# A two-layer graph network: the spherical products are formed in layer 0's edge loop and stored in place of in layer 1's

**Profiler page.** How to read it: one execution, slowest core, us unless ns; L and a number is a source line. 1 busy time by engine, 2 the same in 40 slices (tenths; PEclk the granted TensorE clock), 3 DMA queues, 4 the chain that set the end, 5 groups by cost and what they waited for, 6 DMA issues and landing times. The chain is left out here.

```text
span 4619.4 us, 79707 instructions
## 1 busy us (share of the span) xinstructions
PE 3161.8 (68%) x16868; PEld 1973.1 (43%) x16868; DVE 2870.6 (62%) x5241; ACT 1957.4 (42%) x3808; POOL 2190.5 (47%) x2274
## 2 busy tenths in 40 slices
PE   0013666666666666663359999999999999947884
PEld 0001554445454544442124444444444444426663
DVE  6566787778787887779943333333333333357776
ACT  0411444444444444442024444444444444436662
POOL 0003676667676776661035555555555555510001
PEclk9567888888888898887789999999999999979997
DMA  1844333433433443331146665666666656625662
GB/s 54 327 149 127 115 113 110 114 114 114 115 113 111 116 117 114 110 111 29 66 137 178 181 184 175 182 177 181 179 180 183 176 179 180 183 83 165 185 186 65
DMA packets 440627, 655.47 MB, mean 142 GB/s; under 512 B 81381, under 2 KB 294943, under 8 KB 440578
## 3 DMA queue, kind: packets, MB, share of 16 engines
q1 hardware_dynamic: 305410, 319.26, 24.0%
q0 software_dynamic: 98304, 268.57, 20.1%
q10 hardware_dynamic: 36864, 67.13, 3.8%
HBM read 530.01 MB, written 124.50 MB: 142 GB/s over the span
## 5 line engine op out<-in xcount | busy, mean ns | idle before, releaser
L662 POOL DMA_INDIRECT l_G<-rows_d,l_sidx x1024 | 1159.4, 1132 | 518.8 <-issue 288.4
L1059 POOL DMA_INDIRECT l_G<-rows_d,l_sidx x1024 | 969.9, 947 | 760.3 <-issue 323.8
L686 PE MATMUL l_A<-ident,l_G 128*128 128x128 f32 x1024 | 195.0, 321 | 614.9 <-DVE l_oht L820 503.4
L1267 DVE TENSOR_SCALAR l_oht<-l_lo,mine_bc 128x512 bf16<-128x512 bf16 x256 | 96.4, 377 | 786.5 <-DMA l_sh<-sh_d 716.4
L1198 ACT ACTIVATE l_h<-l_H,l_cols 128x512 f32<-128x512 f32 x512 | 348.5, 681 | 460.1 <-remote 270.5
L730 PE MATMUL l_accp<-l_we,l_ohe 128*128 128x256 f32 x2048 | 517.1, 398 | 0.0
L686 PEld LDWEIGHTS l_A<-ident,l_G 128*128 128x128 f32 x1024 | 126.9, 159 | 712.2 <-issue 371.6
L730 PEld LDWEIGHTS l_accp<-l_we,l_ohe 128*128 128x128 f32 x2048 | 398.4, 206 | 48.4
L758 ACT ACTIVATE l_e<-l_A 128x512 f32<-128x512 f32 x256 | 152.9, 597 | 586.3 <-remote 298.6
L1414 PE MATMUL ag_accp<-ag_msg,ag_pick 128*128 128x128 f32 x2048 | 294.9, 288 | 135.6 <-DVE ag_msg L1469 94.2
L878 DVE TENSOR_TENSOR l_we<-l_we,l_G 128x512 f32<-128x512 f32 x256 | 175.1, 684 | 272.5 <-issue 234.8
(11 more groups left out here) (189 smaller groups left out, 6459.8 us busy)
## 6 DMA issues: line engine op xcount, KB each, us to landing
msg_d<-l_msg ACTq DMA_DIRECT2D x256, 256.0 KB
ag_msg<-msg_d SPq DMA_DIRECT2D x256, 256.0 KB, 2.8
l_G<-rows_d,l_sidx POOLq DMA_INDIRECT x2048
l_lo<-mark_d SPq DMA_DIRECT2D x256, 128.0 KB
l_lo<-code_d SPq DMA_DIRECT2D x256, 128.0 KB
l_fd<-dst_d SPq DMA_DIRECT2D x256, 96.0 KB
l_pd<-dst_d SPq DMA_DIRECT2D x256, 96.0 KB
l_ea<-ea_d SPq DMA_DIRECT2D x256, 96.0 KB
```

The costliest lines, as they stand in the source:

```text
L662: nc.gpsimd.indirect_dma_start(out=G[:, s, j, :], out_offset=None, in_=rows_d[0][:, :], in_offset=bass.IndirectOffsetOnAxis(ap=sidx[:, hal ...
L686: nc.tensor.matmul(av[:, j, :], G[:, s, j, 0:C], ident[:, :], is_transpose=True, start=(j == 0), stop=False, skip_group_check=True)
L1059: nc.gpsimd.indirect_dma_start(out=G[:, s, j, :], out_offset=None, in_=rows_d[1][:, :], in_offset=bass.IndirectOffsetOnAxis(ap=sidx[:, hal ...
```

**Timings so far.**

- time, median of 3 (lowest to highest): 4634.78 us (4622.68 to 4641.87)
- the profiled execution: time, span: 4621.27 us, 4619.4 us
- layer 0 edge loop, 800 to 1900 us of the span: 167 items, 6.6 us each; VectorE busy 883.46, TensorE 723.59, ScalarE 487.00 us; granted clock 0.88, DMA engines 0.40
- layer 1 edge loop, 2600 to 3800 us of the span: 178 items, 6.74 us each; TensorE busy 1117.30, ScalarE 566.62, VectorE 460.73 us; granted clock 0.99, DMA engines 0.61

**Task.**

```python
# layer 0
a = f_src[src] + f_dst[dst];  e = where(a >= 0, a, 0.2 * a)
sa = exp(e - segment_max(e)[dst]) / segment_sum(...)[dst]
rst = segment_sum(f_v[src] * sa, dst)
# layer 1
h = silu(silu(edge_attr @ fc1 + b1) @ fc2 + b2)
scale = h @ fc3 + b3
msg = silu(x_src @ W_node * scale + edge_sh @ W_sh)
alpha = softmax(attention network of x_src, x_dst, edge_attr, axis=0)
agg = segment_sum(msg * mean of alpha over heads, dst)
```

**Patch.** Layer 0's loop also loads the 16 attributes of each item (two transfers), forms the eight products on TensorE, copies them out of PSUM on ScalarE and stores them to DRAM, 256 KB an item. Layer 1's loop drops the two attribute transfers and the products, loads the stored 256 KB, and adds them from SBUF. The distribution of `W_sh` into bfloat16 parts moves to the start of layer 0's block too. `H`, idle in that stage, lends the room for the new buffers, and layer 0 takes the one free PSUM bank.

```diff
         ea_d = dram("ea_d", [3 * EA, EP], BF16)
         sh_d = dram("sh_d", [3 * SH, EP], BF16)
         msg_d = dram("msg_d", [NI, P, TJ * C], F32)
+        sph_d = dram("sph_d", [NI, P, TJ * C], F32)
 
 
         ident = sb("ident", [P, P], F32)
...
@@ -599,10 +600,24 @@
                 oh_e = sb("l0_ohe", [P, 2, TJ, P], F32, st)
                 we_t = sb("l0_we", [P, 2, TJ, 2 * C], F32, st)
                 rest_of = sb("l0_rest_of", [P, R], F32, st)
+                spare = H[:, :, :].rearrange("p n c -> p (n c)")
+                sph_t = spare[:, 0:R * IT].rearrange("p (k e) -> p k e", e=IT)
+                sh_t = spare[0:4 * SH, R * IT:R * IT + U * IT // 2].bitcast(BF16).rearrange("p (k e) -> p k e", e=IT)
+                room = spare[:, R * IT + U * IT // 2:NBT * C]
+                w_sh_t = room[0:4 * SH, 0:C].bitcast(BF16).rearrange("p (k c) -> p k c", c=C)
+                small, small_rest = (room[0:SH, k * C:(k + 1) * C] for k in (1, 2))
+                small_cut = room[0:SH, 6 * C // 2:9 * C // 2].bitcast(BF16).rearrange("p (m c) -> p m c", c=C)
                 A = [ps(f"l0_A{k}", [P, IT], F32, st) for k in range(2)]
                 W = [ps(f"l0_W{k}", [P, TJ, C], F32, st) for k in range(2)]
                 OH = ps("l0_OH", [P, TJ, P], F32, st)
                 accp = [ps(f"l0_accp{k}", [P, IT], F32, st) for k in range(2)]
+                SPH = ps("l0_SPH", [P, TJ, C], F32, st)
+                s_small = sem("l0_small_loaded", st)
+                s_cut = sem("l0_small_cut", st)
...
@@ -638,9 +653,12 @@
                             if after(i, U):
                                 hold(sp, sp_passed,
                                      (a_ready, i - U + 1),
-                                     (top_ready, i - U + 1))
+                                     (top_ready, i - U + 1),
+                                     (sph_ready, i - U + 1))
                             sp.dma_start(lo_t[:, s, 0:IT], mark_d[bass.ds(off, IT)].partition_broadcast(P)).then_inc(ld[s], 16)
                             sp.dma_start(fd_t[:, s, :], dst_d[0][bass.ds(row, P), :]).then_inc(ld[s], 16)
+                            sp.dma_start(sh_t[0:3 * SH, s, :], sh_d[:, bass.ds(off, IT)]).then_inc(ld[s], 16)
+                            sp.dma_start(sh_t[3 * SH:4 * SH, s, :], sh_d[0:SH, bass.ds(off, IT)]).then_inc(ld[s], 16)
 
                         def step(lap, u):
                             rows(lap, u, 0)
...
@@ -669,6 +687,23 @@
 
                     @block.tensor
                     def _(pe):
+                        pe.wait_ge(s_cut, 5)
+                        pe.wait_ge(s_placed, 16 * 6)
+
+                        def attributes(lap, u, d):
+
+                            i, s, lp = item(lap, u, d)
+                            if not exists(i, NI):
+                                return
+                            sv = sh_t[:, s, :].rearrange("p (j e) -> p j e", j=TJ)
+                            pe.wait_ge(ld[s], 64 * (lp + 1))
+                            if after(i, 1):
+                                pe.wait_ge(sph_copied, i)
+                            for j in range(TJ):
+                                nc.tensor.matmul(SPH[:, j, :], sv[0:3 * SH, j, :], w_sh_t[0:3 * SH, 0, :], start=True, stop=False)
+                                last = nc.tensor.matmul(SPH[:, j, :], sv[:, j, :], w_sh_t[:, 1, :], start=False, stop=True)
+                            last.then_inc(sph_ready, 1)
+
                         def front(lap, u, d):
                             i, s, lp = item(lap, u, d)
                             if not exists(i, NI):
...
@@ -733,17 +768,47 @@
 
                         def step(lap, u):
                             front(lap, u, 2)
+                            attributes(lap, u, 0)
                             turn(lap, u, 0)
                             collect(lap, u, -1)
                         run_items(pe, step)
 
                     @block.scalar
                     def _(act):
+                        act.dma_start(small, w_sh).then_inc(s_small, 16)
+                        act.wait_ge(s_cut, 5)
+                        for half, parts in enumerate(((0, 0, 0), (1, 1, None, 2))):
+                            for group, m in enumerate(parts):
+                                if m is not None:
+                                    act.dma_start(w_sh_t[group * SH:(group + 1) * SH, half, :],
+                                                  small_cut[:, m, :]).then_inc(s_placed, 16)
+
+                        def lay(lap, u, d):
+
+                            i, s, lp = item(lap, u, d)
+                            if not exists(i, NI):
+                                return
+                            g, gl = ring(s, lp)
+                            act.wait_ge(sph_ready, i + 1)
+                            if after(i, R):
+                                act.wait_ge(kept[g], 16 * gl)
+                            nc.scalar.activation(sph_t[:, g, :], SPH[:, :, :].rearrange("p j c -> p (j c)"),
+                                                 ACT.Copy).then_inc(sph_copied, 1)
+
+                        def keep(lap, u, d):
+                            i, s, lp = item(lap, u, d)
+                            if not exists(i, NI):
+                                return
+                            g, gl = ring(s, lp)
+                            act.wait_ge(sph_copied, i + 1)
+                            act.dma_start(sph_d[bass.ds(i, 1), :, :].rearrange("a p c -> (a p) c"),
+                                          sph_t[:, g, :]).then_inc(kept[g], 16)
+
                         def whose(lap, u, d):
                             i, s, lp = item(lap, u, d)
                             if not exists(i, NI):
                                 return
-                            act.wait_ge(ld[s], 32 * (lp + 1))
+                            act.wait_ge(ld[s], 64 * (lp + 1))
                             if after(i, 2):
                                 act.wait_ge(oht_ready, i - 1)
                             nc.scalar.activation(who_t[:, s % 2, :], lo_t[:, s, 0:IT], ACT.Abs).then_inc(who_ready, 1)
...
@@ -797,14 +862,27 @@
                             bring(lap, u, 2)
                             weights(lap, u, 0)
                             onehots(lap, u, 0)
+                            lay(lap, u, 0)
                             whose(lap, u, 4)
+                            keep(lap, u, 0)
                         run_items(act, step)
+                        for k in range(R):
+                            act.wait_ge(kept[k], 16 * (NI // R))
 
                     @block.vector
                     def _(dve):
                         for t, v in ((acc0, 0.0), (q_t[:, :, :], 0.0), (lo_t[:, :, IT:IT + 2], -FAR)):
                             nc.vector.memset(t, v).then_inc(zeroed, 1)
                         dve.wait_ge(zeroed, 3)
+                        nc.vector.memset(w_sh_t, 0.0).then_inc(s_cut, 1)
+                        dve.wait_ge(s_small, 16)
+                        nc.vector.tensor_copy(small_cut[:, 0, :], small).then_inc(s_cut, 1)
+                        dve.wait_ge(s_cut, 2)
+                        nc.vector.tensor_tensor(small_rest, small, small_cut[:, 0, :], ALU.subtract).then_inc(s_cut, 1)
+                        dve.wait_ge(s_cut, 3)
+                        nc.vector.tensor_copy(small_cut[:, 1, :], small_rest).then_inc(s_cut, 1)
+                        dve.wait_ge(s_cut, 4)
+                        nc.vector.tensor_tensor(small_cut[:, 2, :], small_rest, small_cut[:, 1, :], ALU.subtract).then_inc(s_cut, 1)
 
                         def onehot(lap, u, d):
 
...
@@ -1021,16 +1097,26 @@
                             if after(i, U):
                                 hold(sp, sp_passed,
                                      (a1p, i - U + 1),
-                                     (h1p, i - U + 1),
-                                     (sh_ready, i - U + 1))
+                                     (h1p, i - U + 1))
                             sp.dma_start(lo_t[:, s, :], code_d[bass.ds(off, IT)].partition_broadcast(P)).then_inc(ld[s], 16)
                             sp.dma_start(pd_t[:, s, :], dst_d[1][bass.ds(row, P), :]).then_inc(ld[s], 16)
-                            for t, d, n in ((ea_t, ea_d, EA), (sh_t, sh_d, SH)):
-                                sp.dma_start(t[0:3 * n, s, :], d[:, bass.ds(off, IT)]).then_inc(ld[s], 16)
-                                sp.dma_start(t[3 * n:4 * n, s, :], d[0:n, bass.ds(off, IT)]).then_inc(ld[s], 16)
+                            sp.dma_start(ea_t[0:3 * EA, s, :], ea_d[:, bass.ds(off, IT)]).then_inc(ld[s], 16)
+                            sp.dma_start(ea_t[3 * EA:4 * EA, s, :], ea_d[0:EA, bass.ds(off, IT)]).then_inc(ld[s], 16)
+
+                        def products(lap, u, d):
+
+                            i, s, lp = item(lap, u, d)
+                            if not exists(i, NI):
+                                return
```

(61 more changed lines are left out.)

**Predicted.** Layer 1 was taken as paced by SyncE, layer 0 by VectorE together with the chain from one-hot to weighing. 4635 - 120 (layer 1) + 100 (layer 0) gave about 4615 us, range 4515 to 4730.

**After the run.** The edit cost 0.7% of the run time.

| | before | changed |
|---|---|---|
| time, median of 11 runs | 4627.73 us | 4658.86 us |
| ratio to before, 95% interval | | 1.007 (1.0051 to 1.009) |
| profiled execution, span | 4619.4 us | 4660.4 us |
| layer 0, first to last accumulation | 1676.6 us | 1758.6 us |
| layer 0's last accumulation to layer 1's first message | 251.5 us | 244.2 us |

A forecast was written before the change was run, and what follows sets the result against it.

The forecast's parts named there:

- Layer 0 pays about 100 us for the products: Layer 0's loop: some items have slack, so the products on TensorE cost 0.4 x 256, about 100 us.
- At most 0.56 us an item, 143 us: Layer 0, TensorE: the new products inside the chain cost at most 0.56 x 256 = 143 us.
- They cost because they stand ahead of the transposes, in a chain that arrives last in most items: Layer 0: products precede the transposes in the chain to the weighing, before which VectorE idles 272.5 us.
- Eviction, store and SyncE's two more transfers in layer 0 are free: Layer 0: eviction and store come after ScalarE's part of the chain; SyncE rises to about 5.7 us, under 6.6.
- SyncE paces layer 1: Layer 1's loop: SyncE starts six transfers an item, its holds never wait, and it sets the 6.74 us an item.
- One transfer costs about 0.5 us, two go and one comes, so layer 1 saves 128 us, or 120: Layer 1, SyncE: falls by 0.5 us an item, 0.5 x 256 = 128 us saved, trimmed to 120.
- TensorE loses its products in layer 1 too, so no next bound comes at once: Layer 1, TensorE: loses the eight products, 0.56 us, so it does not become the next bound at once.
- 192 KB more an item cost a little: Layer 1: each item brings 192 KB more, so the 128 us saved are trimmed to 120.

**Why the forecast of a small gain was wrong.**

The forecast was a fall from 4635 to 4615 us; measured was a rise from 4628 to 4659. The main cause of the outcome: the eight small matmuls lengthen TensorE's item in layer 0, where the loop pays for them (82 us), and layer 1 gave back far less than they cost (31.5 us). Added alone to the kernel before they made it 1.77% slower (1.33 to 2.21%), about 83 us; taken out of the changed kernel they left it 0.37% faster than before (0.21 to 0.52%), against 0.70% slower with them.

- **"Layer 0 pays about 100 us for the products": held in size.** From first to last accumulation the stage grew from 1676.6 to 1758.6 us, 82 us or 0.32 an item, where 0.4 was taken. The size depends on the chip: on another one the changed layer 0 took 1812.7 us, and that of the kernel before with five empty instructions an item added to ScalarE 1706.6.
- **"At most 0.56 us an item, 143 us": not a bound.** The 0.56 us were read at TensorE's full clock. In layer 0 the products took 0.96 us in the 31% of the items that ran at the lower one, 0.69 in the mean. That the loop paid less than half of this is due to slack that the forecast took off by feel, so its 100 us came near in part by luck.
- **"They cost because they stand ahead of the transposes, in a chain that arrives last in most items": too narrow.** With the products behind the transposes layer 0 took 1754.2 us, the same. VectorE's wait went from the weighing (403.1 to 168.5 us) to the scaling of the accumulator (27.9 to 257.3 us), which waits for TensorE's last matmuls of the item. TensorE's whole step counts, not its order. Averaged over items 20 to 244 of each trace, the stretch from first transpose to transposed weights grew from 2.4 to 3.2 us, 0.8 and not the 0.56 read in layer 1. The median grew from 1.97 to 2.65, the ninth decile, where TensorE runs at the lower speed, from 3.67 to 4.75. VectorE's own work covers 3.63 us from the end of the one-hot, so the longer chain is hidden at full speed and paid at the lower one and after every pause of ScalarE. In those 225 items VectorE's wait before the weighing was 233 us before, 190 of it in the 77 items in which ScalarE started the eviction more than 1 us late, and 353 us changed, 250 of it in 89 such items. So about half of the growth lies in items with a pause and half in the others.
- **"Eviction, store and SyncE's two more transfers in layer 0 are free": held for the store, nearly for the rest.** With the store left out the kernel stood at 1.0077 of before, against 1.007 with it; with the store started by SyncE layer 0 took 1808.8 against 1812.7 us on the same chip. Eviction and transfers were not taken out alone. On one chip layer 0 took 1796.5 us with the products alone and 1814.1 with all of the change but the store, so they may cost some 18 us, which is not far above the difference of two executions. Five empty instructions an item on ScalarE cost 0.29%. SyncE was expected at 5.7 us an item; its time without waits rose from 4.50 to 4.66 us.
- **"SyncE paces layer 1": held.** SyncE's holds, at which it waits for a free buffer, waited 0.5 us in the loop before and 8.4 us changed. Once it had four transfers to start (the load left out, or started by ScalarE), they waited 156 and 137 us, and the wait of VectorE's one-hot for a transfer fell from 396.2 to under 25 us.
- **"One transfer costs about 0.5 us, two go and one comes, so layer 1 saves 128 us, or 120": this is the step that failed.** The loop went from 1707.3 to 1675.8 us, 31.5 us. SyncE's own time, the loop less its waits, fell from 6.69 us an item with six transfers to 6.54 with five, so what remained was 0.15 in place of 0.5. With four it was about 5.9. By these the two attribute transfers were worth 0.39 us each and the new load, with its hold and its address, about 0.6. This split is an estimate, for SyncE's own time does not go by the transfers alone: in layer 0 two more raised it by only 0.16 us. The 0.5 came from comparing SyncE across two loops whose other work differs.
- **"TensorE loses its products in layer 1 too, so no next bound comes at once": wrong as well.** With SyncE relieved the loop stopped at 1655 us, only 52 us under the kernel before, so even a free load could not have paid 120. What sets 6.49 us an item there stays open. Taking out the holds that keep the gathers back made the loop 45 us longer (1744.6 against 1699.7), but in that kernel SyncE still started five transfers and hardly waited (8.6 us), so it does not tell what stands behind SyncE.
- **"192 KB more an item cost a little": not seen.** With the load started by ScalarE, the same bytes moved as in the changed kernel and layer 1 took 1655.7 us, against 1675.8 in the changed kernel and 1655.0 with no load at all. The Trainium skill says in "DMA: Bandwidth & Descriptors", section "Issuing engines are not separate DMA queues", that starting DMAs on several engines saves only the time of the sequencer that initiates them. These runs agree: the 20 us saved were SyncE's.

Sum of what was measured: +82 in layer 0, -31.5 in layer 1, -9.5 elsewhere, 41 us between the profiled spans and 31 between the medians; forecast was +100 and -120.

**What to carry to other kernels.**

Before work is moved from one loop to another, ask in each loop what the work's engine leaves free at its slow speed and after a stall, not at its best: here eight matmuls that take 0.56 us together at full speed and 0.96 at the lower clock cost 0.32 us an item in a loop where TensorE was busy 66% of the time. Where the engine that starts transfers is the pace, price each start by leaving that very one out, with its hold and its address, and find out how far behind the next bound lies before counting the gain. A load moved to another engine's queue tells in one run whether bytes or starts are the cost.

**What the runs showed of the hardware.**

ScalarE stands still for about 4 us now and then, with its inputs long there. Timeline of the changed kernel in layer 0; L721 are the first transposes of a step, L823 evicts the scores, L747 are the transposed weights, L858 is their eviction, L956 the weighing:

```profile
1396.94 0.65 PE L721 MATMUL l_A<-ident,l_G 128*128 128x128 f32 x4 [0.79 <-DVE l_oht L898]
...
1398.27 0.60 ACT L823 ACTIVATE l_e<-l_A 128x512 f32<-128x512 f32 x1 [0.64 <-issue]
...
1398.97 0.60 PE L747 MATMUL l_W<-ident,l_w 128*128 128x128 f32 x4
...
1403.54 0.60 ACT L858 ACTIVATE l_we<-l_W 128x512 f32<-128x512 f32 x1 [4.67 <-remote]
...
1404.26 0.69 DVE L956 TENSOR_TENSOR l_we<-l_we,l_G 128x512 f32<-128x512 f32 x1 [3.82 <-ACT l_we L858]
...
1406.07 0.98 PE L721 MATMUL l_A<-ident,l_G 128*128 128x128 f32 x4 [4.65 <-DVE l_oht L898]
```

The transposed weights were done at 1399.57 and ScalarE had been idle since 1398.87, but the eviction started at 1403.54, and VectorE lost 3.82 us. Over items 9 to 246 of layer 0 this eviction starts more than 1.5 us after its transposes in 68 items of the kernel before (324 us in all), in 88 of the changed one (292 us) and in 85 of the one with five empty instructions added (362 us). In the changed kernel 53 of the 87 distances from one such item to the next are 50 to 59 of ScalarE's recorded instructions. Items with a lag of over 1 us make up 271 of the 327 us by which 225 items of the kernel before, from weighing to weighing, exceed 5.2 us an item. What these pauses are was not found; no run here removes them.

TensorE's clock was granted at 0.88 of full speed in layer 0 and 0.98 in layer 1 of the changed kernel, a mean of the full 2.4 GHz and the lower level of 1.2. In the timeline above the slow transposes (0.98 us against 0.65) follow such a stop, in which TensorE had been idle 4.65 us. Over items 20 to 239 such slow transposes stand behind 53 of 62 lags of more than 1.5 us in the kernel before and behind 44 of 82 in the changed one, and behind none of the other 158 and 138 items. The Trainium skill ("TensorE: Matmul & The Clock Gate", section "HAM oscillation — how this bites in real kernels") describes this kind of swing, in which a wait inside the loop sends the array back to its slow clock; the rows shown agree. A pause of ScalarE is thus often paid twice, as a wait and as slower matmuls behind it.
